# Graph layer with residual norm: the next pair's edge sums move between blocks 2 and 3 of layer 1, and the transposed h is made ahead of the messages

## What was changed

PE no longer takes the sums of the next pair ahead of layer 1, but after its first two blocks. ACT makes `hT_hi` of the next pair ahead of the messages' `m_hi` of the pair behind it; DVE makes `h` between the low parts of z blocks 1 and 2, and makes the message parts after `hT_lo`. The semaphore that says that the sums are done is raised by the first matmul of block 2.

```diff
+    SUMS_AFTER = 2
...
                 z_high(i, PAIR, (2, 3))
-                m_high(next_rounds)
                 for a in range(2):
                     hT_high(2 * i + 2 + a, a, P)
+                m_high(next_rounds)
...
-            def layer1(i, cols, tiles_done):
+            def layer1(i, cols, tiles_done, sums_of=None):
                 pe.wait_ge(hT_hi_done, tiles_done)
                 for f in range(KB):
+                    if f == SUMS_AFTER and sums_of is not None:
+                        pair_sums(sums_of)
                     pe.wait_ge(z_read, 4 * i + f + 1)
...
-                        if f == 0 and m == 0:
+                        if f == SUMS_AFTER and m == 0:
                             t.then_inc(sums_done, 1)
...
             with pe.Fori(0, LOOPED) as i:
-                pair_sums(i + 1)
-                layer1(i, PAIR, 2 * i + 2)
+                layer1(i, PAIR, 2 * i + 2, i + 1)
                 layer2(i, 2 * i, 0)
...
             i = PAIRS - 1
-            pair_sums(PAIRS)
-            layer1(i, PAIR, 2 * i + 2)
+            layer1(i, PAIR, 2 * i + 2, PAIRS)
...
                 next_rounds = rounds(dve, i + 2)
+                for a in range(2):
+                    make_h(2 * i + 2 + a, a, i + 1, (i + 1) % 2, P)
                 for f in range(2, KB):
                     z_low(i, f, PAIR)
-                for a in range(2):
-                    make_h(2 * i + 2 + a, a, i + 1, (i + 1) % 2, P)
-                m_parts(next_rounds)
                 make_h2(2 * i, 0, i, slot, i % 2, P)
                 for a in range(2):
                     hT_low(2 * i + 2 + a, a, P)
+                m_parts(next_rounds)
                 make_h2(2 * i + 1, 1, i, slot + 1, i % 2, P)
...
             i = PAIRS - 1
-            for f in range(KB):
+            for f in range(2):
                 z_low(i, f, PAIR)
             make_h(TILES - 1, 0, PAIRS, PAIRS % 2, REST)
+            for f in range(2, KB):
+                z_low(i, f, PAIR)
```

## What the kernel has to compute

```python
msg = jax.nn.relu(x[src] + edge_attr)
agg = jax.ops.segment_sum(msg, dst, num_segments=x.shape[0])
h = x + agg
h = jax.nn.relu(h @ W1 + b1) @ W2 + b2
h = x + h
mean = h.mean(axis=0)
var = h.var(axis=0)
h = (h - mean) * jax.lax.rsqrt(var + BN_EPS) * gamma + beta
return _layernorm(x + h, axis=-1)
```

## Baseline

| | |
|---|---|
| time, median of 3 | 868.68 us (860.57 to 869.4) |
| profiled execution | 864.85 us, span 863.1 us |
| PE busy | 726.1 us (84%) |
| DVE busy | 600.9 us (70%) |
| ACT busy | 366.0 us (42%) |
| POOL busy | 397.6 us (46%) |
| edge loads, 256 KB | 3.7 us median from issue to landing |
| x_in loads, 512 KB | no median on the page |
| PE idle ahead of the sums L695, on DVE's one-hot L890 | 57.0 us, 26 times |
| DVE idle on x_in ahead of h L899, 50 to 440 us | 4.1 us, 5 times |

### One profiled run, no edit

How to read it: one execution, slowest core, us unless ns; L and a number is a source line. 1 busy time by engine, 2 the same in 40 slices (tenths; PEclk the granted TensorE clock), 3 DMA queues, 4 the chain that set the end, 5 groups by cost and what they waited for, 6 DMA issues and landing times.

```text
span 863.1 us, 19982 instructions
## 1 busy us (share of the span) xinstructions
PE 726.1 (84%) x3747; PEld 555.7 (64%) x3748; DVE 600.9 (70%) x1230; ACT 366.0 (42%) x739; POOL 397.6 (46%) x504
## 2 busy tenths in 40 slices
PE   2289999999999999999999997774796912889995
PEld 2179989889989899898989885561586300222331
DVE  6246776776776877778787776553563499788987
ACT  2135445445455454555545443332332002444555
POOL 1344435334334434366466466577400895567000
PEclk8589999999999999999999999885596565797997
DMA  4566766766566665777868778889602103999996
GB/s 150 119 143 155 190 160 160 189 154 162 131 159 168 172 131 110 171 182 157 205 164 188 167 160 176 182 186 188 120 3 69 53 0 92 407 407 373 328 325 237
DMA packets 82595, 150.89 MB, mean 175 GB/s; under 512 B 8896, under 2 KB 9054, under 8 KB 82574
## 3 DMA queue, kind: packets, MB, share of 16 engines
q0 software_dynamic: 19296, 35.14, 26.9%
q1 hardware_dynamic: 39886, 74.58, 25.3%
q10 hardware_dynamic: 23392, 40.97, 14.6%
HBM read 121.79 MB, written 28.87 MB: 175 GB/s over the span
## 4 chain that ended last, share of the span: by engine, by line
PE 52%; issue 16%; DMA 9%; DVE 8%; POOLq 6%; POOL 5%; ACT 2%; SPq 1%; ACTq 1%; DVEq 0%
PE ps_z L718 21%; PE ps_o L728 19%; DMA out_dram<-u_out 4%; POOL idx L477 4%; PE ps_turn L705 3%; POOLq L285 3%; DVE stats L1050 3%; PE ps_sum L695 2%; PE ps_sum L696 2%; DMA x_in<-in_x_dram 2%; DVE u_out L1043 2%; POOLq L477 2%; DMA x_tail<-in_x_dram 2%; PE ps_o L772 1%; ACT u_out L649 1%
## 5 line engine op out<-in xcount | busy, mean ns | idle before, releaser
L481 POOL DMA_INDIRECT mess<-in_x_dram,idx x134 | 228.3, 1704 | 82.0 <-issue 74.1
L477 POOL COPY idx<-src_col 128x1 int32 x134 | 87.0, 649 | 238.2 <-issue 119.0
L573 ACT ACTIVATE z_full<-ps_z,b_col 128x256 f32<-128x256 f32 (+1 forms) x160 | 75.3, 471 | 220.1 <-PE ps_z L718 216.5
L908 DVE TENSOR_TENSOR zT_lo<-z_full,zT_hi 128x256 fp32r<-128x256 f32 (+1 forms) x160 | 66.6, 418 | 118.5 <-ACT zT_hi L574 118.5
L888 DVE SCALAR_TENSOR_TENSOR m_lo<-mess,m_hi 128x512 fp32r<-128x512 f32 x134 | 91.9, 686 | 60.9 <-ACT m_hi L550 60.9
L504 POOL TENSOR_TENSOR store<-store,bn_a 128x512 f32 (+1 forms) x78 | 96.2, 1262 | 80.3 <-ACT bn_a L636 49.6
L728 PE MATMUL ps_o<-w_hi,zT_hi 128*128 128x512 f32 x316 | 128.7, 407 | 1.2 <-DVE zT_lo L908 1.2
L728 PE MATMUL ps_o<-w_lo,zT_hi 128*128 128x512 f32 x316 | 124.6, 394 | 0.0
L728 PE MATMUL ps_o<-w_hi,zT_lo 128*128 128x512 f32 x316 | 124.3, 393 | 0.0
L550 ACT ACTIVATE m_hi<-mess 128x512 fp32r<-128x512 f32 x134 | 78.6, 631 | 86.9 <-DMA mess<-in_x_dram,idx 76.6
L695 PE MATMUL ps_sum<-m_hi,onehot 128*128 128x512 f32 x134 | 61.9, 462 | 57.0 <-DVE onehot L890 57.0
(11 more groups left out here) (161 smaller groups left out, 1107.0 us busy)
## 6 DMA issues: line engine op xcount, KB each, us to landing
mess<-in_edge_attr_dram SPq DMA_DIRECT2D x134, 256.0 KB, 3.7
x_in<-in_x_dram ACTq DMA_DIRECT2D x39, 512.0 KB
x_tail<-in_x_dram ACTq DMA_DIRECT2D x39, 512.0 KB, 5.4
out_dram<-u_out SPq DMA_DIRECT2D x39, 512.0 KB, 5.0
h_spilled<-store SPq DMA_DIRECT2D x16, 512.0 KB
store<-h_spilled SPq DMA_DIRECT2D x16, 512.0 KB, 7.9
mess<-in_x_dram,idx POOLq DMA_INDIRECT x134, 5.4
store<-in_L_gnn_W_dram SPq DMA_DIRECT2D x2, 1024.0 KB, 6.9
```

The source lines that it names most:

```text
L477: nc.gpsimd.tensor_copy(idx[s][:], src_col[:, bass.ds(col, 1)]).then_inc(idx_copied, 1)
L481: nc.gpsimd.indirect_dma_start(out=mess[:, s, :], out_offset=None, in_=x, in_offset=bass.IndirectOffsetOnAxis(ap=idx[s][:, 0:1], axis=0), ...
L573: nc.scalar.activation(z_full[:, f % 2, 0:cols], ps_z[f % 2][:, 0:cols], ACT.Relu, bias=b1_col[:, f:f + 1])
```

## Expected

PE was taken to bound the one-round pairs, GpSimd's gathers the stretch towards the end. Terms: +15 us PE waits, +2 messages, -1.5 end, -1 start, about +14 us, giving 882 us, range 866 to 898.

## Measured

Slower: a run takes 5.2% more time than it did.

The changed kernel took 912.49 us (median; 909.74 to 913.5) and the kernel before 869.04 us beside it: ratio 1.0518, 95% interval 1.0448 to 1.0588. The forecast was 882 us with a range of 866 to 898, so the direction was right and the size far too small: 14 us forecast, 43 us measured.

A forecast was written before the change was run, and what follows sets the result against it.

The forecast's parts named there:

- That h would wait for x and layer 2 for h: On DVE, h ahead of z_low 2 and 3 waits for x; layer 2's third block, due at 8.04 us, leaves the load 4.2 us.
- The landing of x, taken as 4.8 us and as left alone by the change: Typical x load estimated to land in 4.8 us, so PE waits 0.6 us per one-round pair.
- 15 us for all: PE's waits before GpSimd takes over: +13 us over some 21 one-round pairs, with the few late loads counted in.
- the 5.5 us up to which nothing had to wait: Before the change, x issued at 2.1 us and h started at 7.64 us, so landings up to 5.5 us cost nothing.
- Some 21 one-round pairs, until GpSimd takes over: PE-bound pairs that each wait 0.6 us (+13 us); towards the end GpSimd's gathers set the pace instead.
- The gain at the end, 3 us less 1.5 us for the late x load: After the last gather two layer 1 blocks are already done: about 3 us saved, the late x load taking 1.5 back.
- The gain at the start, 1 us: At the kernel's start the change may gain 1 us.
- The messages' delay of 2 us on GpSimd: Messages made 2.3 us later delay GpSimd once by as much, entered in the sum as +2 us.
- The rival, x in under 4.2 us, 863 us: x nearly always lands in time, nothing waits, today's x stalls vanish, the end saves 3 us; no separate chance given.

## Looking back

### Why the prediction had the direction right and the size wrong

**Main cause of the measured outcome.** DVE makes the next pair's h ahead of the low parts of z blocks 2 and 3, and h waits for a 512 KB load of x. DVE does its work in the order of its program, so z_low 2 and 3, which had nothing to do with x, came to wait for it, and layer 2 on PE behind them: 51.7 us on zT_lo, where the kernel before had 1.2. With h put back behind the four z blocks, and all else of the change kept, the kernel took 862.32 us instead of 912.49. That move alone, made in the kernel before, took 911.68 us. With the order kept but each x load issued a pair sooner, 870.8 us. The Trainium skill says in "PSUM — Partial Sum Buffer", section "Engine vs sequencer instructions", that the queues of ScalarE, VectorE and GpSimdE are strict FIFO. The trace agrees: z_low of block 2 began 1.20 us behind h in every stalled pair looked at (310.12 and 311.32 us in one).

**That h would wait for x and layer 2 for h: right.** The step was worked out from one pair of the trace: x issued 2.1 us after layer 1's first matmul, layer 2's third block due at 8.04 us, so 4.2 us for the load. In the changed kernel h answered one load after 5.72 us, and layer 2's third block began 1.43 us late (PE stood idle for 1.26 us of it), where landing less 4.2 gives 1.5.

**The landing of x, taken as 4.8 us and as left alone by the change: the step that failed.** It was about 6 us (median 5.96 over the 2nd to 13th x load). With it the wait of a typical pair is 1.8 us and not 0.6. Adding up landing less 4.2 over the first 17 loads gives 32 us, and those pairs lost 36.7 us in truth; the forecast had 15 us for all. The value itself, a middle one between an edge load's 3.7 us and the 5.5 us up to which nothing had to wait, was no bad guess for the transfers as they lay before, though that was luck: with h alone moved up in the kernel before, so that the spill of h2 still left 4.4 us ahead of the x load, h began 4.84 us after the issue (median). What failed was to take the load as undisturbed. Messages made later free their slots later, so SP issues the edge loads later, and the spill store, which comes behind them in SP's program, slid from 3.1 us ahead of the x load to 0.3 us behind it. Both kernels with the later messages (the changed one and the one with h put back) have the spill 0.3 us behind the x load; both without (the kernel before and the one with h alone moved up) have it 3.1 and 4.4 us ahead. With the spill held back until h was made, h began 4.50 us after the issue (median) where the hold reached, and the kernel took 893.85 us: 18.6 us less than the changed kernel, and that though the hold reached only 12 of the 16 spills. The changed kernel has the contrast too: its 14th x load, the one without a spill beside it, was answered after 4.52 us, and its neighbours after 5.79 and 6.21 us. The Trainium skill, in "DMA: Bandwidth & Descriptors", section "Issuing engines are not separate DMA queues", has transfers issued by ScalarE, SyncE and GpSimd run on the same 16 DMA engines and interleave. The 5.89 us with and 4.37 us without a spill beside the load, in one run, agree with that.

The spill isn't all of it. Two loads took 9.05 and 7.12 us (the 3rd and 4th), and the pairs behind them lost 12 of the 36.7 us. And there is no spill beside the loads from the 19th on; h still began 4.2 to 7.3 us after the issue up to the 33rd. What made those loads late was not tried.

**"Some 21 one-round pairs, until GpSimd takes over": too few.** The loss grew until the 32nd x load (+31.4 us at the 18th, +46.6 at the 32nd). With PE late, POOL stood ahead of its index copies for 258.2 us instead of 208.7 between 50 and 620 us, and didn't run ahead as it had done. Pairs with two rounds gave the load no more time to speak of: from the 24th to the 33rd load, where PE waited, it was for the time from issue to h less 4.2 to 4.8 us. With h alone moved up in the kernel before, h came 3.9 to 6.5 us after the issue between 316 and 570 us, and PE stood in every one of these pairs.

**The gain at the end, 3 us less 1.5 us for the late x load: right in size.** From the first layer 1 matmul behind the last long row of sums to the layer 1 of the last tile, of 16 rows, the kernel before took 26.5 us:

```profile
617.80 1.05 PE L718 MATMUL ps_z<-hT_hi,w_hi 128*128 128x256 f32 x4
...
644.31 0.51 PE L718 MATMUL ps_z<-hT_hi,w_hi 128*128 128x16 f32 x4
```

and the changed kernel, whose two first blocks were done by then, 24.4 us:

```profile
665.91 1.05 PE L721 MATMUL ps_z<-hT_hi,w_hi 128*128 128x256 f32 x4
...
690.27 0.51 PE L721 MATMUL ps_z<-hT_hi,w_hi 128*128 128x16 f32 x4
```

That is 2.1 us given back, with a wait for zT_lo of 0.9 us in it.

**The gain at the start, 1 us: too small.** The first x load left 5.2 us sooner. Before, layer 1 of the first pair stood behind the sums of the second, whose messages PE waited for; now two blocks are done by then. It comes with the moved sums and messages: with h put back behind the four z blocks the first x load left at 59.83 us, and with h alone moved up at 65.48 us, where the kernel before had 65.15. It may be why the kernel with h put back beats the one before, by 0.6%; no run takes it alone.

**The messages' delay of 2 us on GpSimd.** No run isolates it. With h put back behind the z blocks it is in the 862.32 us, which is under the kernel before, so the rest of the change gives back at least as much.

**The rival, x in under 4.2 us, 863 us.** It was seldom so. In the changed kernel h began 4.2 to 4.3 us after the issue at best (in 6 of the first 37 pairs), and later in all others; with h alone moved up in the kernel before it began in under 4.2 us three times (3.8 to 3.9 us). But 863 us is about what the change gives once the waiting is taken off z_low (862.32 us).

### What to carry to other kernels

An operation that waits for a load must not stand ahead of work that the busiest engine needs soon and that doesn't need the load: ask, for each instruction moved up in an in-order queue, which wait it carries with it and who is behind it. A trace in which nobody waits for a load gives only an upper bound for its landing, and only beside the transfers that leave with it there; before it is put on the critical path, take its landing as that bound, or measure it. And a step that comes later on one engine moves the transfers that it releases: look at which of them now leave beside the load that has become critical.

### What the runs showed of the hardware

- Two 512 KB transfers that leave 0.3 us apart, one in and one out, cost the load of x about 1.5 us (in one run, from issue to the reader's start: 5.89 to 6.28 us in three pairs with the store beside it, a median of 4.50 us in 13 pairs without).
- A table look-up on DVE's queue took 310 ns, but 1257 ns where it began (226.8 us) while two short DVE operations (226.57 us, 0.75 us) still ran; the two look-ups with their register work filled 226.7 to 229.1 us, between z_low 1 and h.
- After a stop of PE of 4.6 us (94.80 to 99.78 us of the changed kernel), the layer 2 matmuls took 0.63 us instead of 0.40:

```profile
94.80 0.39 PE L731 MATMUL ps_o<-w_hi,zT_lo 128*128 128x512 f32 x1
...
99.78 0.79 PE L731 MATMUL ps_o<-w_hi,zT_hi 128*128 128x512 f32 x1 [4.59 <-DVE zT_lo L909]
100.37 0.63 PE L731 MATMUL ps_o<-w_lo,zT_hi 128*128 128x512 f32 x1
```

The granted clock was 0.50 of full speed from 100.4 to 102.4 us, which is the lower of its two levels (1.2 and 2.4 GHz), and 1.00 again from 106 to 110 us; the kernel before had 1.00 in both stretches. So this wait cost more than itself: the pair behind the 3rd x load took 20.5 us, 7.5 more than before for a wait of 4.6, and the pair behind the 4th 17.6 us, 4.6 more for a wait of 2.7.
